# Gated expert tiles in a four-stage transformer block: tile addresses loaded in pairs, odd weights fetched by ScalarE, output scaling placed between the gating operations

## The chip, the cores and the metric

The kernel runs on one core of one Trainium2 chip. The metric is the device time of the whole program in microseconds. Three runs of the kernel before took 1420.13, 1420.41 and 1423.01 us, so the median is 1420.41 us.

## The reference, cut to what matters

The program computes a block of four stages on 4 sequences of 1024 tokens with 128 channels: attention, a mixture of experts, a state-space scan, and the same mixture of experts again. Only the two mixtures of experts are touched. For each token the two best of 16 experts are chosen and their gated hidden layers (176 wide) are weighted and added; a shared layer is added too.

```python
top_vals, top_idx = jax.lax.top_k(scores, TOPK)              # TOPK = 2 of 16 experts
h = jnp.einsum('td,edh->teh', xf, w1) + b1                   # 128 -> 176
g = jnp.einsum('td,edh->teh', xf, w3) + b3
a = jax.nn.silu(h) * g
y = jnp.einsum('teh,ehd,te->td', a, w2, cw) + cw @ b2        # cw: the two weights of a token
z = jax.nn.silu(xf @ sw1 + sb1) * (xf @ sw3 + sb3) @ sw2 + sb2
return (y + z).reshape(shape)
```

## The kernel before

Each mixture of experts (`feed_forward`, run twice, tags f1 and f2) has two blocks. `route_and_share` normalizes the tokens, computes the router, gives every (token, expert) pair a slot in a table in HBM (`slots`), sorted by expert, and computes the shared layer. At its end VectorE works out, for 80 tiles of 128 slots, which expert each tile belongs to (`keep.expert`) and at which slot it starts (`keep.source`), L1374 to L1376.

`experts` (L1387) then walks over the 80 tiles. The order of work is written out by hand for each engine, and semaphores tie the engines together:

- SyncE (L1418 to L1430) reads the expert's number of tile i into a register (L1422), issues the DMA of the expert's first-layer weights, 128 x 372 floats, into a ring of 8 (L1423), issues the DMA of the tile's rows `xs`, 128 x 130 floats, into a ring of 12 (L1428), and reads the next tile's start (L1430). A weight slot comes free with the semaphore `a` (the gated hidden tile is complete), a row slot when the tile's output has been scattered.
- TensorE runs three things in each turn i: the transposition of tile i (L1464, called T here), the three hidden matmuls of tile i-1 (L1473 to L1475, called H: first half of w1, the remainders of w1 and w3, first half of w3), a read of the expert's number (L1476), and the output matmuls of tile i-3 (L1484, called Y, two matmuls in fp32, x4 in the trace).
- ScalarE copies the transposed tile from PSUM (L1495) and computes the two Silu pieces of the tile before it (L1503, L1504).
- VectorE, in turn i, makes the two pieces of the gated hidden tile `aT` of tile i (L1524 and L1527, which raises `a`) and then scales the output of tile i-2 out of PSUM into `y` (L1534). `aT` is double-buffered: L1524 of tile i waits until Y of tile i-2 is done (`y_ps`), and Y of tile j+1 waits until `y` of tile j has been taken.
- GpSimd scatters each `y` to HBM by an indirect DMA (L1447).

The semaphore `h` is raised once for each tile, after the third hidden matmul:

```python
nc.tensor.matmul(h[:, 1, :], w[:, P:2 * P], xsT[:, j % 2, :], start=True, stop=True).then_inc(s["h"], 1)
```

After the 80 tiles the scattered outputs are loaded back in four pieces, the two outputs of each token are added (GpSimd) and the sum is added to x (VectorE, L1539).

Of the kernel before, what the change touches and what calls it, by code (L numbers as in the profile page):

```python
# [1088 lines left out]
def route_and_share(nc, ctx, dram, keep, tag, slots_dram):  # L1089
# [177 lines left out]
    def _(dve):  # L1267
# [29 lines left out]
        for b in range(B):  # L1297
# [50 lines left out]
            if b + 1 == B:  # L1348
# [26 lines left out]
                v.tensor_copy(keep.source[:, :], first_f[:, :])  # L1375
# [11 lines left out]
def experts(nc, ctx, dram, keep, tag, slots_dram, parted_dram, out):  # L1387
# [9 lines left out]
    aT = sb("aT", [P, 2, 2, P])  # L1397
# [14 lines left out]
    def _(sp):  # L1412
# [5 lines left out]
        first = sp.value_load(keep.source[0:1, 0:1], min_val=0, max_val=SLOTS - P)  # L1418
        for i in range(N):
            if i >= W_RING:  # L1420
                sp.wait_ge(s["a"], i - W_RING + 1)
            e = sp.value_load(keep.expert[0:1, i:i + 1], min_val=0, max_val=E - 1)  # L1422
            sp.dma_start(w13[:, i % W_RING, :], keep.w13[bass.ds(e * P, P), :]).then_inc(w_in[i % W_RING], 16)  # L1423
            r = i % XS_RING
            if i >= XS_RING:
                j = i - XS_RING
                sp.wait_ge(sent[j % Y_RING], 16 * (j // Y_RING + 1))
# [26 lines left out]
    def _(pe):  # L1454
# [4 lines left out]
        for i in range(N + 3):  # L1459
# [5 lines left out]
            if 1 <= i <= N:  # L1465
# [7 lines left out]
                nc.tensor.matmul(h[:, 0, :], w[:, 0:P], xsT[:, j % 2, :], start=True, stop=True)  # L1473
                nc.tensor.matmul(h[0:LOW + FH, 2, :], w[:, 2 * P:HIDDEN], xsT[:, j % 2, :], start=True, stop=True)
                nc.tensor.matmul(h[:, 1, :], w[:, P:2 * P], xsT[:, j % 2, :], start=True, stop=True).then_inc(s["h"], 1)  # L1475
                which[j] = nc.tensor.value_load(keep.expert[0:1, j:j + 1], min_val=0, max_val=E - 1)  # L1476
            if 3 <= i:
                j = i - 3
                e = which.pop(j)
                pe.wait_ge(s["a"], j + 1)  # L1480
                if j >= 1:
                    pe.wait_ge(s["y"], j)
                for c in range(2):
                    mm = nc.tensor.matmul(ps[:, 1, 0:D], aT[:, j % 2, c, :], w2[:, bass.ds(e * (2 * D) + c * D, D)],  # L1484
                                          start=(c == 0), stop=(c == 1))
                mm.then_inc(s["y_ps"], 1)

    @block.scalar
    def _(act):
# [20 lines left out]
    def _(dve):  # L1510
# [6 lines left out]
        for i in range(N + 2):  # L1517
            if i < N:
# [30 lines left out]
def feed_forward(nc, ctx, dram, keep, tag, slots_dram, parted_dram, out=None):  # L1549
# [221 lines left out]
```

## Time and profile before

| what | value |
|---|---|
| median of 3 runs | 1420.41 us |
| the profiled execution's own time | 1415.28 us |
| its span in the trace | 1413.6 us |
| TensorE busy | 1076.6 us (76%) |
| VectorE busy | 880.1 us (62%) |
| ScalarE busy | 653.6 us (46%) |
| GpSimd busy | 451.6 us (32%) |

The span is what the trace covers of one execution; 1.7 us lie around it. PE is TensorE, PEld its weight loads, DVE VectorE, ACT ScalarE, POOL GpSimd, SP SyncE; a q behind the name (SPq, ACTq) marks instructions of that engine's sequencer, such as register work and DMA issues, which aren't counted as busy. In the tile names, f1e_ and f2e_ are the two expert blocks, `w` read from HBM is the expert's first-layer weights, and `ps` is PSUM.

### The profile page before, as it was taken

The numbers are of one execution on the slowest core, as the hardware profiler recorded it, in microseconds if no ns is written. First come the engines' busy times: TensorE is split into PE (matmuls) and PEld (weight loads), VectorE is DVE, ScalarE is ACT, GpSimd is POOL, SyncE is SP. The second block draws the span as 40 slices with busy tenths as digits, with TensorE's granted clock in tenths as the row PEclk, the third lists the DMA queues.
The fourth block names the chain that finished last, engine by engine and source line by source line (L and its number), as shares of the span: only waits on it lengthen the run. The fifth ranks groups of instructions, "written<-read, shape, count | busy, mean of one in ns | idle before, by whom it ended". The sixth has DMA issues, their size and how long they took to land. (4 is left out here: it accounts for less than half of the span.)

```text
span 1413.6 us, 23865 instructions
## 1 busy us (share of the span) xinstructions
PE 1076.6 (76%) x7000; PEld 632.5 (45%) x7000; DVE 880.1 (62%) x2533; ACT 653.6 (46%) x1301; POOL 451.6 (32%) x556
## 2 busy tenths in 40 slices
PE   4754799999999999988797476775375983777671
PEld 3533344444444444425464365564234653556550
DVE  4896978888888888834566244443636672444442
ACT  5553056666666666664561244443302630444440
POOL 1244012112221122210177244443300574343444
PEclk8786589999999999999899699998667996999996
DMA  2024223322332223200013355554200122555556
GB/s 73 22 68 123 41 48 65 55 37 37 75 59 51 50 61 62 51 17 3 12 52 81 89 145 141 140 144 119 87 0 1 41 70 67 139 139 140 146 139 189
DMA packets 118631, 108.84 MB, mean 77 GB/s; under 512 B 32117, under 2 KB 104102, under 8 KB 118474
## 3 DMA queue, kind: packets, MB, share of 16 engines
q1 hardware_dynamic: 109034, 87.76, 26.5%
q0 software_dynamic: 9216, 19.02, 4.0%
q8 instruction: 61, 1.00, 0.3%
q10 hardware_dynamic: 256, 0.53, 0.2%
q14 instruction: 64, 0.52, 0.1%
HBM read 79.40 MB, written 33.64 MB: 80 GB/s over the span
## 5 line engine op out<-in xcount | busy, mean ns | idle before, releaser
L906 DVE TENSOR_REDUCE b_mx<-b_ps_sm 128x1 f32<-128x512 f32 (+3 forms) x768 | 380.2, 551 | 64.6 <-PE b_ps_sm L822 36.2
L785 ACT ACTIVATE b_probs<-b_ps_sm 128x1024 f32<-128x1024 f32 (+3 forms) x384 | 290.8, 808 | 197.4 <-PE b_ps_sm L860 196.8
L838 PE MATMUL b_ps_o<-b_probs,v 128*9 128x512 f32 (+3 forms) x1536 | 161.9, 494 | 0.5 <-POOL b_probs L766 0.3
L766 POOL TENSOR_SCALAR_AFFINE_SELECT b_probs<-b_probs 128x512 f32<-128x512 f32 x128 | 81.2, 635 | 202.9 <-ACT b_probs L785 202.9
L818 PE MATMUL b_ps_sm<-b_k_stack,b_q_stack 72*128 72x512 bf16 (+1 forms) x480 | 144.0, 341 | 1.2
L1447 POOL DMA_INDIRECT parted<-f1e_y,f1e_xs x80 | 76.6, 957 | 125.3 <-DVE f1e_y L1534 125.3
L1447 POOL DMA_INDIRECT parted<-f2e_y,f2e_xs x80 | 76.6, 957 | 125.2 <-DVE f2e_y L1534 125.2
L822 PE MATMUL b_ps_sm<-b_maskneg,b_ident_b 128*128 128x128 bf16 x512 | 114.8, 230 | 0.0
L860 PE MATMUL b_ps_sm<-b_q_stack,b_k_stack 75*128 75x512 bf16 (+1 forms) x480 | 110.5, 327 | 0.0
L1151 POOL DMA_INDIRECT slots<-f2rows,f2slot x64 | 63.2, 988 | 120.4 <-DVE f2slot L1341 101.2
L818 PE MATMUL b_ps_sm<-k_stack,q_stack 72*128 72x512 bf16 (+3 forms) x288 | 89.7, 361 | 10.8 <-POOL b_maskneg L740 9.8
L818 PEld LDWEIGHTS b_ps_sm<-b_k_stack,b_q_stack 72*128 72x128 bf16 x480 | 45.6, 100 | 107.8 <-DVE b_mx L906 70.1
L1524 DVE SCALAR_TENSOR_TENSOR f2e_aT<-f2e_ps,f2e_w,f2e_sil 128x128 f32<-128x128 f32 x80 | 28.1, 351 | 102.9 <-PE f2e_ps L1484 73.4
L1524 DVE SCALAR_TENSOR_TENSOR f1e_aT<-f1e_ps,f1e_w,f1e_sil 128x128 f32<-128x128 f32 x80 | 28.1, 351 | 102.3 <-PE f1e_ps L1484 77.8
L1151 POOL DMA_INDIRECT slots<-f1rows,f1slot x64 | 63.7, 995 | 70.0 <-ACT f1rows L1235 50.8
L1484 PE MATMUL f1e_ps<-w,f1e_aT 128*128 x320 | 59.5, 311 | 32.0 <-DVE f1e_y L1534 30.4
L1484 PE MATMUL f2e_ps<-w,f2e_aT 128*128 x320 | 57.7, 304 | 27.9 <-DVE f2e_y L1534 24.5
L860 PE MATMUL b_ps_sm<-q_stack,k_stack 75*128 75x512 bf16 (+3 forms) x288 | 68.4, 335 | 3.2 <-ACT b_probs L785 1.7
L751 POOL CAST b_max_parts<-b_top 128x32 bf16<-128x32 f32 x32 | 6.7, 209 | 196.4 <-DVE b_top L912 195.4
L1484 PEld LDWEIGHTS f1e_ps<-w,f1e_aT 128*128 128x128 f32 x320 | 44.5, 200 | 46.4 <-issue 46.4
L1495 ACT COPY f2e_xsT<-f2e_ps 128x128 f32<-128x128 f32 x80 | 21.3, 266 | 90.9 <-PE f2e_ps L1464 90.5
L822 PEld LDWEIGHTS b_ps_sm<-b_maskneg,b_ident_b 128*128 128x128 bf16 x512 | 52.5, 102 | 22.2 <-issue 3.7
(314 smaller groups left out, 2086.1 us busy)
## 6 DMA issues: line engine op xcount, KB each, us to landing
f1e_w<-w SPq DMA_DIRECT2D x80, 186.0 KB, 2.4
f2e_w<-w SPq DMA_DIRECT2D x80, 186.0 KB, 2.4
b_k_stack<-k_parts SPq DMA_DIRECT2D x30, 192.0 KB
b_q_stack<-q_parts SPq DMA_DIRECT2D x90, 64.0 KB
f1e_xs<-slots SPq DMA_DIRECT2D x80, 65.0 KB
f2e_xs<-slots SPq DMA_DIRECT2D x80, 65.0 KB
f1e_back<-parted SPq DMA_DIRECT2D x4, 1024.0 KB, 9.4
f2e_back<-parted SPq DMA_DIRECT2D x4, 1024.0 KB, 9.4
```

Of the source, the lines that this page charges most:

```text
L766: nc.gpsimd.affine_select(out=blk, in_=blk, compare_op=ALU.is_ge, fill=0.0, base=0, pattern=[[0, G], [1, P]], channel_multiplier=-1).then_ ...
L785: nc.scalar.activation(probs[:, i % 3, 2 * hp:2 * hp + 2, 0:w], ps_s[:, hp, :, 0:w], ACT.Exp, scale=SCALE).then_inc(s["exp"], 1)
L818: mm = nc.tensor.matmul(out, q_stack[r][0:KROWS, j, qt * P:(qt + 1) * P], k_stack[r][0:KROWS, j, c:c + keys], start=True, stop=not on_diag ...
L822: mm = nc.tensor.matmul(out[:, keys - P:keys], ident_b[:, :], maskneg[:, :], start=False, stop=True, skip_group_check=True)
L838: mm = nc.tensor.matmul(ps_o[32 * j:32 * j + HD + 1, lo - hf * HALFQ:HALFQ], keep.v[:, b * NT + kb, g * G + j, :], probs[:, i % 3, j, 0:w] ...
L860: mm = nc.tensor.matmul(ps_s[:, hp, jj, 0:w], k_stack[r][0:SROWS, j, kb * P:(kb + 1) * P], q_stack[r][0:SROWS, j, lo:lo + w], start=True, ...
L906: nc.vector.tensor_reduce(mx[:, u % 2, c // HALFQ, j * NT + qt:j * NT + qt + 1], ps_sm[:, bank_of[at], 0:keys], AX_X, ALU.max).then_inc(s[ ...
L1151: nc.gpsimd.indirect_dma_start(out=slots_dram, out_offset=bass.IndirectOffsetOnAxis(ap=keep.slot[:, k, t:t + 1], axis=0), in_=keep.rows[:, ...
L1447: nc.gpsimd.indirect_dma_start(out=parted_dram, out_offset=bass.IndirectOffsetOnAxis(ap=where, axis=0), in_=y[:, i % Y_RING, :], in_offset ...
L1484: mm = nc.tensor.matmul(ps[:, 1, 0:D], aT[:, j % 2, c, :], w2[:, bass.ds(e * (2 * D) + c * D, D)], start=(c == 0), stop=(c == 1))
L1495: nc.scalar.copy(xsT[:, i % 2, :], ps[:, 0, 0:P]).then_inc(s["xT"], 1)
L1524: v.scalar_tensor_tensor(out=aT[:, i % 2, 0, :], in0=h[:, 1, :], scalar=bias[:, 1:2], in1=sil[:, i % 2, 0, :], op0=ALU.add, op1=ALU.mult)
```

## The change

In `route_and_share` the two index tables become one more: `keep.plan` holds, for each pair of tiles, both starts and both weight rows (expert times 128). In `experts`, SyncE reads the four numbers of a pair by one instruction, without the checks of their bounds, and issues the even tile's weights and the rows of both tiles. ScalarE issues the odd tiles' weights: the first two ahead of its loop, and then one after the Silu pieces of every second turn, five tiles ahead. `aT` gets a third buffer, so that L1524 (now L1541) waits for Y of tile i-3. VectorE's scaling of the output (L1534, now L1548) moves between the two gating operations. `h` is raised by each of the three hidden matmuls, so that the first Silu waits for the first of them alone.

```diff
-                v.tensor_copy(keep.source[:, :], first_f[:, :])
+                v.tensor_copy(keep.plan[:, :, 0:2], first_f[:, :].rearrange("p (m i) -> p m i", i=2))
+                v.tensor_scalar(keep.plan[:, :, 2:4], expert_f[:, :].rearrange("p (m i) -> p m i", i=2), float(P), None, ALU.mult)
...
+W_AHEAD = 5
+A_RING = 3
...
-        first = sp.value_load(keep.source[0:1, 0:1], min_val=0, max_val=SLOTS - P)
-        for i in range(N):
-            if i >= W_RING:
-                sp.wait_ge(s["a"], i - W_RING + 1)
-            e = sp.value_load(keep.expert[0:1, i:i + 1], min_val=0, max_val=E - 1)
-            sp.dma_start(w13[:, i % W_RING, :], keep.w13[bass.ds(e * P, P), :]).then_inc(w_in[i % W_RING], 16)
...
-            sp.dma_start(xs[:, r, :], slots_dram[bass.ds(first, P), :]).then_inc(xs_in[r], 16)
-            if i + 1 < N:
-                first = sp.value_load(keep.source[0:1, i + 1:i + 2], min_val=0, max_val=SLOTS - P)
+        for m in range(N // 2):
+            _, (first, second, row, _) = nc.values_load_multi_w_load_instructions(
+                keep.plan[0:1, m, :], engines=[sp.engine], min_val=0, max_val=SLOTS - P,
...
+            if 2 * m >= W_RING:
+                sp.wait_ge(s["a"], 2 * m - W_RING + 1)
...
+            sp.dma_start(w13[:, 2 * m % W_RING, :], keep.w13[bass.ds(row, P), :]).then_inc(w_in[2 * m % W_RING], 16)
+            for i, at in ((2 * m, first), (2 * m + 1, second)):
...
+                sp.dma_start(xs[:, r, :], slots_dram[bass.ds(at, P), :]).then_inc(xs_in[r], 16)
...
-                nc.tensor.matmul(h[:, 0, :], w[:, 0:P], xsT[:, j % 2, :], start=True, stop=True)
-                nc.tensor.matmul(h[0:LOW + FH, 2, :], w[:, 2 * P:HIDDEN], xsT[:, j % 2, :], start=True, stop=True)
+                nc.tensor.matmul(h[:, 0, :], w[:, 0:P], xsT[:, j % 2, :], start=True, stop=True).then_inc(s["h"], 1)
+                nc.tensor.matmul(h[0:LOW + FH, 2, :], w[:, 2 * P:HIDDEN], xsT[:, j % 2, :], start=True, stop=True).then_inc(s["h"], 1)
...
     def _(act):
+        def fetch(n):
+            row = nc.scalar.value_load(keep.plan[0:1, n // 2, 3:4], min_val=0, max_val=(E - 1) * P)
+            if n >= W_RING:
+                act.wait_ge(s["a"], n - W_RING + 1)
+            nc.scalar.dma_start(w13[:, n % W_RING, :], keep.w13[bass.ds(row, P), :]).then_inc(w_in[n % W_RING], 16)
+
+        for n in range(1, W_AHEAD, 2):
+            fetch(n)
...
-                    act.wait_ge(s["h"], i - 1)
+                    act.wait_ge(s["h"], 3 * (i - 1))
...
-                act.wait_ge(s["h"], j + 1)
+                act.wait_ge(s["h"], 3 * j + 1)
...
+                act.wait_ge(s["h"], 3 * j + 2)
                 nc.scalar.activation(sil[LOW:LOW + FH, j % 2, 1, :], h[0:FH, 2, :], ACT.Silu, bias=bias[0:FH, 2:3]).then_inc(s["sil"], 1)
+            if (i + W_AHEAD) % 2 and i + W_AHEAD < N:
+                fetch(i + W_AHEAD)
...
                 dve.wait_ge(s["sil"], 2 * i + 1)
-                if i >= 2:
-                    dve.wait_ge(s["y_ps"], i - 1)
...
-                v.scalar_tensor_tensor(out=aT[:, i % 2, 0, :], in0=h[:, 1, :], scalar=bias[:, 1:2],
+                dve.wait_ge(s["h"], 3 * i + 3)
+                if i >= A_RING:
+                    dve.wait_ge(s["y_ps"], i - A_RING + 1)
+                v.scalar_tensor_tensor(out=aT[:, i % A_RING, 0, :], in0=h[:, 1, :], scalar=bias[:, 1:2],
                                        in1=sil[:, i % 2, 0, :], op0=ALU.add, op1=ALU.mult)
-                dve.wait_ge(s["sil"], 2 * i + 2)
-                v.scalar_tensor_tensor(out=aT[low, i % 2, 1, :], in0=h[low, 2, :], scalar=bias[low, 3:4],
-                                       in1=sil[low, i % 2, 1, :], op0=ALU.add, op1=ALU.mult).then_inc(s["a"], 1)
             if 2 <= i:
...
                 v.tensor_scalar(y[:, j % Y_RING, :], ps[:, 1, 0:D], xs[:, j % XS_RING, D + 1:D + 2], None,
                                 ALU.mult).then_inc(s["y"], 1)
+            if i < N:
+                dve.wait_ge(s["sil"], 2 * i + 2)
+                v.scalar_tensor_tensor(out=aT[low, i % A_RING, 1, :], in0=h[low, 2, :], scalar=bias[low, 3:4],
+                                       in1=sil[low, i % 2, 1, :], op0=ALU.add, op1=ALU.mult).then_inc(s["a"], 1)
```

The first place is SyncE's queue in the middle of the first expert block; ISA rows are register work. This is one tile before:

```order
L1422 TENSOR_LOAD f1expert
L1422 ISA x2
L1423 ISA
L1423 DMA f1e_w<-w 128x372
L1428 ISA
L1428 DMA f1e_xs<-slots 128x130
L1430 TENSOR_LOAD f1source
L1430 ISA x2
```

And this is a pair of tiles now:

```order
L1422 TENSOR_LOAD f1plan
L1429 ISA
L1429 DMA f1e_w<-w 128x372
L1435 ISA
L1435 DMA f1e_xs<-slots 128x130
L1435 ISA
L1435 DMA f1e_xs<-slots 128x130
```

A pair took four register loads, each with its checks, and four DMA issues; it takes one register load and three DMA issues now.

The second place is ScalarE's queue in the same block, where two turns stood like this before:

```order
L1495 COPY f1e_xsT<-f1e_ps 128x128
L1503 ACTIVATE f1e_sil<-f1e_ps,f1e_w 128x128
L1504 ACTIVATE f1e_sil<-f1e_ps,f1e_w 48x128
L1495 COPY f1e_xsT<-f1e_ps 128x128
L1503 ACTIVATE f1e_sil<-f1e_ps,f1e_w 128x128
L1504 ACTIVATE f1e_sil<-f1e_ps,f1e_w 48x128
```

And two turns now:

```order
L1508 COPY f1e_xsT<-f1e_ps 128x128
L1516 ACTIVATE f1e_sil<-f1e_ps,f1e_w 128x128
L1518 ACTIVATE f1e_sil<-f1e_ps,f1e_w 48x128
L1496 TENSOR_LOAD f1plan
L1496 ISA x2
L1499 ISA
L1499 DMA f1e_w<-w 128x372
L1508 COPY f1e_xsT<-f1e_ps 128x128
L1516 ACTIVATE f1e_sil<-f1e_ps,f1e_w 128x128
L1518 ACTIVATE f1e_sil<-f1e_ps,f1e_w 48x128
```

The register load and the DMA issue of an odd tile's weights stand behind the second Silu of every second turn, and ahead of the next copy.

The third place is VectorE's queue there, before:

```order
L1524 SCALAR_TENSOR_TENSOR f1e_aT<-f1e_ps,f1e_w,f1e_sil 128x128
L1527 SCALAR_TENSOR_TENSOR f1e_aT<-f1e_ps,f1e_w,f1e_sil 48x128
L1534 TENSOR_SCALAR f1e_y<-f1e_ps,f1e_xs 128x128
L1524 SCALAR_TENSOR_TENSOR f1e_aT<-f1e_ps,f1e_w,f1e_sil 128x128
L1527 SCALAR_TENSOR_TENSOR f1e_aT<-f1e_ps,f1e_w,f1e_sil 48x128
```

And now:

```order
L1541 SCALAR_TENSOR_TENSOR f1e_aT<-f1e_ps,f1e_w,f1e_sil 128x128
L1548 TENSOR_SCALAR f1e_y<-f1e_ps,f1e_xs 128x128
L1552 SCALAR_TENSOR_TENSOR f1e_aT<-f1e_ps,f1e_w,f1e_sil 48x128
L1541 SCALAR_TENSOR_TENSOR f1e_aT<-f1e_ps,f1e_w,f1e_sil 128x128
L1548 TENSOR_SCALAR f1e_y<-f1e_ps,f1e_xs 128x128
```

The scaling stands one operation earlier. TensorE's queue keeps its order.

## Rows read from the trace of the kernel before

**Rows 1.** Groups of the two expert blocks: first and last weight DMA, first and last scaling.
```profile
L1423 SPq DMA_DIRECT2D f1e_w<-w x80: 332/333/367, 789.2 to 970.4; - x80
L1423 SPq DMA_DIRECT2D f2e_w<-w x80: 332/333/464, 1193.3 to 1375.4; - x80
L1534 DVE TENSOR_SCALAR f1e_y<-f1e_ps,f1e_xs x80: 350/351/352, 802.4 to 981.5; 128x128 f32<-128x128 f32 x80
L1534 DVE TENSOR_SCALAR f2e_y<-f2e_ps,f2e_xs x80: 350/351/353, 1205.8 to 1385.7; 128x128 f32<-128x128 f32 x80
L1464 PE MATMUL f2e_ps<-ident,f2e_xs x80: 272/328/473, 1196.1 to 1378.0; 128*128 128x128 f32 x80
```

**Rows 2.** Timeline of SyncE's queue, second expert block: start us, us, instruction.
```profile
1239.36 1.13 SPq L1428 DMA_DIRECT2D f2e_xs<-slots  x1
1241.85 0.33 SPq L1423 DMA_DIRECT2D f2e_w<-w  x1
1242.38 0.33 SPq L1428 DMA_DIRECT2D f2e_xs<-slots  x1
1244.05 0.33 SPq L1423 DMA_DIRECT2D f2e_w<-w  x1
...
```

**Rows 3.** SyncE's register load of a tile's start: ns min/median/max.
```profile
L1430 SPq TENSOR_LOAD <-f2source x79: 263/271/415, 1194.3 to 1374.1; - x79
```

**Rows 4.** Timeline of TensorE and VectorE, where SyncE was ahead: [idle before, releaser].
```profile
1285.25 0.35 DVE L1534 TENSOR_SCALAR f2e_y<-f2e_ps,f2e_xs 128x128 f32<-128x128 f32 x1
...
1285.85 0.71 PE L1484 MATMUL f2e_ps<-w,f2e_aT 128*128 x4 [0.69 <-DVE f2e_y L1534]
...
1286.39 0.27 PE L1464 MATMUL f2e_ps<-ident,f2e_xs 128*128 128x128 f32 x1
...
1286.50 0.39 PE L1473 MATMUL f2e_ps<-f2e_xsT,f2e_w 128*128 128x128 f32 x2
...
1286.67 0.35 DVE L1524 SCALAR_TENSOR_TENSOR f2e_aT<-f2e_ps,f2e_w,f2e_sil 128x128 f32<-128x128 f32 x1 [1.06 <-PE f2e_ps L1484]
...
1287.42 0.35 DVE L1534 TENSOR_SCALAR f2e_y<-f2e_ps,f2e_xs 128x128 f32<-128x128 f32 x1
```

**Rows 5.** Timeline of TensorE, where rows came late and y had been taken.
```profile
1242.09 0.40 PE L1473 MATMUL f2e_ps<-f2e_xsT,f2e_w 128*128 128x128 f32 x2
...
1242.89 0.52 PEld L1484 LDWEIGHTS f2e_ps<-w,f2e_aT 128*128 128x128 f32 x4 [0.15 <-issue]
1242.90 0.71 PE L1484 MATMUL f2e_ps<-w,f2e_aT 128*128 x4
```

**Rows 6.** Groups of ScalarE: its work for a tile, and its queue's loads and DMA issues.
```profile
L1495 ACT COPY f2e_xsT<-f2e_ps x80: 266/266/267, 1196.6 to 1378.4; 128x128 f32<-128x128 f32 x80
L1503 ACT ACTIVATE f2e_sil<-f2e_ps,f2e_w x80: 367/368/369, 1200.0 to 1380.7; 128x128 f32<-128x128 f32 x80
L1504 ACT ACTIVATE f2e_sil<-f2e_ps,f2e_w x80: 361/361/363, 1200.4 to 1381.1; 48x128 f32<-48x128 f32 x80
L1134 ACTq TENSOR_LOAD <-f2r_taken_i x4: 277/278/279, 1159.3 to 1163.0; - x4
L1135 ACTq DMA_DIRECT2D slots<-in_slot_rows x8: 532/532/676, 755.6 to 1163.7; - x8
```

**Rows 7.** Timeline of ScalarE's queue in the routing block: four loads with their four DMAs.
```profile
755.63 4.40 ACTq L1135 DMA_DIRECT2D slots<-in_slot_rows  x4
```

**Rows 8.** Timeline of GpSimd: an indirect DMA that waits for nothing but its queue.
```profile
721.53 0.96 POOL L1151 DMA_INDIRECT slots<-f1rows,f1slot  x1 [0.30 <-issue]
```

**Rows 9.** Windows: us, busy of PE, PEld, DVE, ACT, POOL, PEclk, DMA share, GB/s.
```profile
1193.00:1205.00 12.00, 5.46 (x28) 4.66 (x29) 1.42 (x4) 3.06 (x10) 0.00 (x0) 0.63 0.41 109
...
1240.00:1260.00 20.00, 14.45 (x93) 11.32 (x93) 8.72 (x25) 8.54 (x26) 8.63 (x9) 1.00 0.52 142
...
1386.00:1413.00 27.00, 0.00 (x0) 0.00 (x0) 7.00 (x5) 0.00 (x0) 11.62 (x5) 0.50 0.76 238
```

**Rows 10.** Timeline of TensorE at the lower clock, at the head of the first expert block.
```profile
794.34 0.64 PE L1473 MATMUL f1e_ps<-f1e_xsT,f1e_w 128*128 128x128 f32 x2
```

**Rows 11.** DMA issues of the page: KB each, median us to landing.
```profile
f2e_w<-w SPq DMA_DIRECT2D x80, 186.0 KB, 2.4
```

More of the change, by code:

```diff
@@ L1396, in experts @@
     sil = sb("sil", [P, 2, 2, P])
-    aT = sb("aT", [P, 2, 2, P])
+    aT = sb("aT", [P, A_RING, 2, P])
     y = sb("y", [P, Y_RING, D])
@@ L1415, in store @@
                 sp.dma_start(out[b].rearrange("(t p) d -> p t d", p=P), keep.x[:, b * NT:(b + 1) * NT, :]).then_inc(keep.stored, 16)
-        first = sp.value_load(keep.source[0:1, 0:1], min_val=0, max_val=SLOTS - P)
-        for i in range(N):
-            if i >= W_RING:
-                sp.wait_ge(s["a"], i - W_RING + 1)
-            e = sp.value_load(keep.expert[0:1, i:i + 1], min_val=0, max_val=E - 1)
-            sp.dma_start(w13[:, i % W_RING, :], keep.w13[bass.ds(e * P, P), :]).then_inc(w_in[i % W_RING], 16)
[L1424 to L1427, printed above, removed]
-            sp.dma_start(xs[:, r, :], slots_dram[bass.ds(first, P), :]).then_inc(xs_in[r], 16)
-            if i + 1 < N:
-                first = sp.value_load(keep.source[0:1, i + 1:i + 2], min_val=0, max_val=SLOTS - P)
+        for m in range(N // 2):
+            _, (first, second, row, _) = nc.values_load_multi_w_load_instructions(
+                keep.plan[0:1, m, :], engines=[sp.engine], min_val=0, max_val=SLOTS - P,
+                skip_runtime_bounds_check_because="both are sums of counts, clamped to the regions where they are made")
+            if 2 * m >= W_RING:
+                sp.wait_ge(s["a"], 2 * m - W_RING + 1)
+            row = nc.s_assert_within(row, min_val=0, max_val=(E - 1) * P,
+                                     skip_runtime_bounds_check_because="the expert's number is clamped to E - 1")
+            sp.dma_start(w13[:, 2 * m % W_RING, :], keep.w13[bass.ds(row, P), :]).then_inc(w_in[2 * m % W_RING], 16)
+            for i, at in ((2 * m, first), (2 * m + 1, second)):
+                r = i % XS_RING
+                if i >= XS_RING:
+                    j = i - XS_RING
+                    sp.wait_ge(sent[j % Y_RING], 16 * (j // Y_RING + 1))
+                sp.dma_start(xs[:, r, :], slots_dram[bass.ds(at, P), :]).then_inc(xs_in[r], 16)
         for j in range(Y_RING):
@@ L1483, in _ @@
                 for c in range(2):
-                    mm = nc.tensor.matmul(ps[:, 1, 0:D], aT[:, j % 2, c, :], w2[:, bass.ds(e * (2 * D) + c * D, D)],
+                    mm = nc.tensor.matmul(ps[:, 1, 0:D], aT[:, j % A_RING, c, :], w2[:, bass.ds(e * (2 * D) + c * D, D)],
                                           start=(c == 0), stop=(c == 1))
@@ L1517, in _ @@
         for i in range(N + 2):
+            bias = w13[:, i % W_RING, HIDDEN:WROW]
+            h = ps[:, 2 + 3 * (i % 2):5 + 3 * (i % 2), 0:P]
             if i < N:
                 dve.wait_ge(s["sil"], 2 * i + 1)
-                if i >= 2:
-                    dve.wait_ge(s["y_ps"], i - 1)
-                bias = w13[:, i % W_RING, HIDDEN:WROW]
-                h = ps[:, 2 + 3 * (i % 2):5 + 3 * (i % 2), 0:P]
-                v.scalar_tensor_tensor(out=aT[:, i % 2, 0, :], in0=h[:, 1, :], scalar=bias[:, 1:2],
+                dve.wait_ge(s["h"], 3 * i + 3)
+                if i >= A_RING:
+                    dve.wait_ge(s["y_ps"], i - A_RING + 1)
+                v.scalar_tensor_tensor(out=aT[:, i % A_RING, 0, :], in0=h[:, 1, :], scalar=bias[:, 1:2],
                                        in1=sil[:, i % 2, 0, :], op0=ALU.add, op1=ALU.mult)
-                dve.wait_ge(s["sil"], 2 * i + 2)
-                v.scalar_tensor_tensor(out=aT[low, i % 2, 1, :], in0=h[low, 2, :], scalar=bias[low, 3:4],
-                                       in1=sil[low, i % 2, 1, :], op0=ALU.add, op1=ALU.mult).then_inc(s["a"], 1)
             if 2 <= i:
@@ L1556, in feed_forward @@
     keep.expert = sb("expert", [P, SLOT_TILES], I32)
-    keep.source = sb("source", [P, SLOT_TILES], I32)
+    keep.plan = sb("plan", [P, SLOT_TILES // 2, 4], I32)
     with ExitStack() as c:
```

## The prediction

> **What bounds the kernel now.** I read the chain of waits first: its shares by line name SyncE's queue and TensorE's output matmuls, and the long chain pieces of the second expert block alternate between them. So I took the two expert blocks, the only stretch that the change touches, and asked for first and last instruction of their groups. From the first weight DMA to the start of the last scaling it is 1193.3 to 1385.7 = 192.4 us, and 789.2 to 981.5 = 192.3 us in the first block [rows 1]: 385 of the profiled 1415.28 us. The rest of the program stays as it is.
>
> Inside a block two things run at almost the same pace.
>
> First, **SyncE's queue**. Between two weight issues lie 1244.05 - 1241.85 = 2.20 us [rows 2], with no wait between them: 0.53 us from the weight issue to the issue of the rows, and 1.67 us from there to the next weight issue. The latter holds one more issue (0.53) and two register loads of 0.27 [rows 3] with their checks, (1.67 - 0.53) / 2 = 0.57 us for each load. A tile is thus 2 x 0.53 + 2 x 0.57 = 2.20 us. Over the block the pace is worse: 1375.4 - 1193.3 = 182.1 us for 79 steps, against 79 x 2.20 = 173.8 us. The missing 8.3 us are hiccups of the queue such as the issue that took 1.13 instead of 0.33 us [rows 2]; since SyncE is never far ahead, each one and each late landing goes straight through.
>
> Second, **a loop of VectorE and TensorE**. Where SyncE was for once ahead, one tile took 1287.42 - 1285.25 = 2.17 us [rows 4]: the scaling starts, 0.60 us later Y of the next tile starts, 0.82 us later the first gating operation starts (it waited for Y to free `aT`), and 0.75 us later, behind both gating operations, the next scaling. 0.60 + 0.82 + 0.75 = 2.17.
>
> So whoever removes only one of the two gains next to nothing. The change attacks both.
>
> **SyncE's share.** A pair of tiles now costs one register load and three issues: 3 x 0.53 + 0.57 = 2.16 us, 1.08 us for a tile (the load has no checks, but reads four numbers: the trace has no such load, so 0.27 us is its lower bound and four single loads with checks, 2.28 us, its upper; I take 0.57, one load as it stands, since the queue shows one instruction). Even the upper bound gives 3.87 / 2 = 1.94 us for a tile. SyncE then runs ahead until its rings stop it, so its hiccups and slow landings are covered by several tiles of lead. What holds it is then the ring of weights (8) and that of rows (12). A row slot comes free when its scatter has landed: that is about 10 us after its transposition at the new pace, some 7 tiles, plus 3 us for the new rows, 9 of 12. A weight slot is asked for five tiles ahead on ScalarE, about 7.4 us at the new pace, against a landing of 2.4 us [rows 11]. Neither binds.
>
> **The loop's share.** With three buffers of `aT`, the first gating operation no longer waits for the Y just done, and the scaling stands right behind it. The loop of Y and scaling becomes 0.82 + 0.60 = 1.42 us [rows 4]. What stands next is TensorE itself. Y to T is 1286.39 - 1285.85 = 0.54 us, T to H 0.11 us [rows 4], and H to Y is 1242.90 - 1242.09 = 0.81 us where Y had nothing to wait for, 0.15 of it the sequencer's issue time behind its own register load [rows 5]. Turn of TensorE: 0.54 + 0.11 + 0.81 = **1.46 us**. As it exceeds 1.42 us by 0.04 only, and VectorE's first gating operation now stands between two scalings, I take 1.50 us for a tile and 1.42 to 1.75 us as the bounds.
>
> **ScalarE's share.** Its own work of a tile is 0.27 + 0.37 + 0.36 us [rows 6], about 1.09 with the gaps. Every second turn it gets a register load and a DMA issue. Four such pairs in the routing block lasted 4.40 us [rows 7], 1.10 each with an issue of 0.53 us [rows 6]; the weight issue takes 0.33 us on SyncE [rows 1], so I price the fetch at 1.10 - 0.20 = 0.90 us. It starts while the second Silu still runs (the load is the queue's work, the Silu the engine's), which hides up to 0.36 us. A pair of turns is 2 x 1.09 + 0.90 - 0.36 = 2.72 us, 1.36 for a tile, and 1.54 if nothing is hidden. The semaphore wait in the fetch is for the gating of a tile that the Silu ahead of it has already waited for, and costs nothing. What is queued behind the fetch is the next copy: T is ready 0.3 us after its start, and the copy is needed a full turn later by H. The first Silu of the tile behind it may come 0.3 us late every second turn, and VectorE has the time until the next Y. Here the Trainium skill speaks differently: the page "DMA: Bandwidth & Descriptors", section "Latency and other measured facts", puts a register load from memory at some 600 ns at least; the trace has 0.28 us [rows 6]. By the page a fetch would be 0.32 us dearer, and a tile on ScalarE 1.52 us, the same as I take for the whole. The trace decides.
>
> **GpSimd and the DMA engines.** The scatter takes 0.96 + 0.30 = 1.26 us when nothing holds it [rows 8], below 1.50. A tile moves its bytes at a DMA share of 0.52 while it lasts 2.20 us [rows 9], that is 1.14 us of all 16 engines; at 1.50 us the share becomes 0.76, which is what the reloading at the end of the block reaches [rows 9]. This cover is thin. The added semaphore increments ride on matmuls that are there anyway, the larger clearing of `aT` and the second small table operation lie in front of a wait for the first rows; I cost them at nothing, and at 0.5 us in each block if uncovered.
>
> **The sum** for one block: first rows 2.8 us after the first DMA (1193.3 to 1196.1) [rows 1]; 79 turns of 1.50 = 118.5 us; from the last T to the last scaling it was 1385.7 - 1378.0 = 7.7 us [rows 1], now 0.11 + 0.81 + 3 x 1.46 + 0.82 = about 6.0 us. The head runs at the lower clock: the mean granted clock of its 12 us is 0.63 [rows 9], and the two passes of L1473 take 0.64 us there and 0.39 at the full one [rows 4, 10]. A turn then costs some 1 us more, for two to three turns: 2.5 us. For hiccups of the queues that remain on the path (TensorE's, VectorE's, ScalarE's) I take half of SyncE's 8.3 us, 4.1. Together 2.8 + 118.5 + 6.0 + 2.5 + 4.1 = 133.9 us in place of 192.4: 58.5 us less, and 117 us in both blocks. Against the profiled 1415.28 us that gives 1298.3; the median of the runs lies 5.1 us over the profiled one, so I say **1303 us**. With 1.42 us, no hiccups and no slow head a block is 121.0 us, 143 us less in all: 1278.
>
> **Rivals.**
> - *TensorE's sequencer (14%).* The register load L1476 is taken up when H has been issued, and H now often waits for nothing earlier, so the gap of 0.15 us in front of Y could be the whole load with its checks, or ScalarE's fetch could push the Silus so far that VectorE scales late. For it speaks that all three loops lie within 0.1 us; against it the row without a wait, which has the load in it already [rows 5]. A turn becomes 1.46 + 0.27 = 1.73 us: 0.23 x 79 x 2 = 36 us above the forecast, 1339.
> - *The DMA engines (13%).* The Trainium skill has a rule that speaks against the second edit: "DMA: Bandwidth & Descriptors", section "Issuing engines are not separate DMA queues", says that transfers issued on several engines interleave on the same 16 DMA engines, and that one saves only the issue time, usually small beside the transfer. As a mechanism of this kernel: if the row reads, the weights and the scatters can't be packed denser than a share of 0.65, between today's 0.52 and 0.76 [rows 9], a tile costs 1.14 / 0.65 = 1.75 us, 0.25 x 79 x 2 = 40 us above the forecast, 1343. For it: the descriptors are small (1488 and 520 bytes) while those of the 0.76 are larger. Against it: the rings are deep, and SyncE's issue time of 2.20 us is today more than the 1.14 us of transfer.
> - *The pair load does not do what it says (4%).* If the one instruction costs as much as four, SyncE stays the bound at 1.94 us for a tile plus its 8.3 us of hiccups: 0.44 x 79 + 4 = 39 us a block, 1381.
> - *Slower (3%).* ScalarE's fetch becomes the bound: its issue waits in order, and nothing behind it starts. It decides the time from the point at which a pair on ScalarE exceeds today's 2 x 182.1 / 79 = 4.61 us [rows 1], that is from a fetch of 4.61 - 2.18 + 0.36 = 2.8 us, three times what the rows show; at 3.5 us a pair is 5.3 us, 0.7 x 40 x 2 = 56 us over today less some 10 us from head and tail: 1466. The longest issue on ScalarE was 0.68 us [rows 6].
>
> **The numbers.** The forecast holds 66% with a range of its own of 1280 to 1322; the two rivals above it hold 27%, around 1340. The range of 1276 to 1348 takes in the lower bound and these two, and leaves out the last two rivals and a little at either end. About 0.2% (2.8 us) is what a measurement of this kernel can tell from no change. All but the last rival and a remainder are faster: faster 0.95, same 0.02, slower 0.03.
>
> **What would show it.** Right: weight issues of SyncE (now L1429) one to a pair, some 3.0 us apart, with waits for `aT` in front; starts of T some 1.5 us apart over the whole block, with no waits for rows after the first few; H to Y again 0.8 us, Y to T 0.54; a DMA share near 0.76 in the blocks, and about 134 us from first weight DMA to last scaling. Wrong: idle time of TensorE in front of T or H that ends with a DMA (the transfers), H to Y above 1 us (the sequencer), the L1541 group waiting for the Silus behind a long fetch (ScalarE), or a pair load above 1 us.

## The result and the profile after

| | before | changed |
|---|---|---|
| median | 1420.27 us (4 runs) | 1266.76 us (4 runs) |
| lowest to highest | 1418.3 to 1423.01 | 1265.33 to 1268.52 |
| profiled execution, its span | 1415.28, 1413.6 | 1267.3, 1265.5 |

The ratio is 0.8919, 95% interval 0.8899 to 0.8938. The forecast was 1303 us with a range of 1276 to 1348: the direction and the account of the two bounds were right, but the turn that stands behind them was priced too long, and the gain of 153.5 us was larger than the range allowed (117 us forecast).

The first and last instructions of the two expert blocks, which answer to [rows 1] (groups of one line: ns min/median/max, first and last start):

```profile
L1429 SPq DMA_DIRECT2D f1e_w<-w x40: 332/333/356, 788.5 to 894.8; - x40
L1429 SPq DMA_DIRECT2D f2e_w<-w x40: 332/333/366, 1118.8 to 1224.4; - x40
L1548 DVE TENSOR_SCALAR f1e_y<-f1e_ps,f1e_xs x80: 342/350/353, 798.9 to 908.2; 128x128 f32<-128x128 f32 x80
L1548 DVE TENSOR_SCALAR f2e_y<-f2e_ps,f2e_xs x80: 340/350/352, 1128.9 to 1237.8; 128x128 f32<-128x128 f32 x80
L1469 PE MATMUL f2e_ps<-ident,f2e_xs x80: 272/272/474, 1122.3 to 1232.2; 128*128 128x128 f32 x80
```

A block now takes 119.7 and 119.0 us in place of 192.3 and 192.4. That is 146 of the 148 us that the span lost; the other 2 us lie in front of, between and behind the blocks. The chain that ended last (part 4 of the page, shares of the span by engine) was led by SyncE's queue before:

```profile
SPq 6%; issue 3%; PE 2%; DMA 2%; DVE 2%; POOL 0%; DVEq 0%; ACT 0%
```

Now TensorE leads it, and SyncE's queue has dropped out:

```profile
PE 9%; DMA 1%; DVE 0%; POOL 0%; SPq 0%; issue 0%; DVEq 0%
```

One turn in the middle of the second block, from the timeline (start us, us, instruction, [idle before, releaser]), answers to [rows 4]:

```profile
1180.61 0.71 PE L1489 MATMUL f2e_ps<-w,f2e_aT 128*128 x4
...
1181.15 0.27 PE L1469 MATMUL f2e_ps<-ident,f2e_xs 128*128 128x128 f32 x1
...
1181.26 0.39 PE L1478 MATMUL f2e_ps<-f2e_xsT,f2e_w 128*128 128x128 f32 x2
...
1181.35 0.35 DVE L1548 TENSOR_SCALAR f2e_y<-f2e_ps,f2e_xs 128x128 f32<-128x128 f32 x1
...
1181.95 0.71 PE L1489 MATMUL f2e_ps<-w,f2e_aT 128*128 x4
...
1182.70 0.35 DVE L1548 TENSOR_SCALAR f2e_y<-f2e_ps,f2e_xs 128x128 f32<-128x128 f32 x1 [0.17 <-PE f2e_ps L1489]
```

Read it twice. Over TensorE: Y to T 0.54, T to H 0.11, H to Y 1181.95 - 1181.26 = 0.69 us, together 1.34. And the loop over VectorE: Y to scaling 1182.70 - 1181.95 = 0.75, scaling to Y 1181.95 - 1181.35 = 0.60, together 1.35. Both sums run from one Y to the next, so they have to agree, and do not tell which of the two sets the pace; the experiment with two output banks below does. From the first T to the last it is 109.9 us for 79 turns, 1.39 each.

The windows of the block (us, busy of PE, PEld, DVE, ACT, POOL, PEclk, DMA share, GB/s) answer to [rows 9]:

```profile
1118.00:1130.00 12.00, 6.85 (x37) 6.54 (x38) 3.53 (x10) 4.11 (x13) 0.50 (x1) 0.57 0.70 195
1150.00:1180.00 30.00, 29.72 (x239) 27.95 (x239) 22.67 (x65) 19.93 (x65) 20.74 (x22) 1.00 0.82 228
1180.00:1210.00 30.00, 29.95 (x241) 28.18 (x240) 22.94 (x66) 20.24 (x66) 20.66 (x23) 1.00 0.85 237
```

The DMA engines were 0.52 busy before and are 0.82 to 0.85 busy now, at 228 to 237 GB/s; no row of the kernel before shows that share with this mix of 1488 and 520 byte rows and scatters. SyncE's queue shows how far it has come off the path: its free-running pair takes 1143.63 - 1141.67 = 1.96 us against 2.7 us that TensorE needs for two tiles, and even an issue pair of 1.62 us does no harm:

```profile
1141.67 0.33 SPq L1429 DMA_DIRECT2D f2e_w<-w  x1
1142.18 0.85 SPq L1435 DMA_DIRECT2D f2e_xs<-slots  x2
1143.63 0.34 SPq L1429 DMA_DIRECT2D f2e_w<-w  x1
1144.15 1.62 SPq L1435 DMA_DIRECT2D f2e_xs<-slots  x2
```

### The profile page after: what moved, and what is told of

Read it like the earlier page. It is cut to its first block and busy times, and to the rows that moved or that the text cites. A ratio compares the mean times of both kernels' runs of the same rounds, so it can differ in the third digit from the quotient of the medians.

```text
span 1265.5 us, 23231 instructions
## 1 busy us (share of the span) xinstructions
PE 1036.2 (82%) x7000; PEld 625.6 (49%) x7000; DVE 880.9 (70%) x2535; ACT 642.9 (51%) x1301; POOL 451.2 (36%) x556
## 5 line engine op out<-in xcount | busy, mean ns | idle before, releaser
L818 PEld LDWEIGHTS b_ps_sm<-k_stack,q_stack 72*128 72x128 bf16 x288 | 28.2, 103 | 73.1 <-DVE b_mx L906 42.7
L1489 PE MATMUL f1e_ps<-w,f1e_aT 128*128 x320 | 56.4, 299 | 2.4 <-DVE f1e_y L1548 2.0
L860 PEld LDWEIGHTS b_ps_sm<-b_q_stack,b_k_stack 75*128 75x128 bf16 x480 | 40.3, 98 | 25.0 <-ACT b_probs L785 3.4
L221 POOL TENSOR_TENSOR a_parts<-a_xnT,a_parts 128x512 bf16<-128x512 f32 x16 | 21.1, 1319 | 85.5 <-ACT a_parts L349 85.0
```

Of the source, the lines that this page charges most:

```text
L221: nc.gpsimd.tensor_tensor(parts[:, n, j % 2, 2, :], r, parts[:, n, j % 2, 1, :], ALU.subtract).then_inc(done, 1)
L818: mm = nc.tensor.matmul(out, q_stack[r][0:KROWS, j, qt * P:(qt + 1) * P], k_stack[r][0:KROWS, j, c:c + keys], start=True, stop=not on_diag ...
L860: mm = nc.tensor.matmul(ps_s[:, hp, jj, 0:w], k_stack[r][0:SROWS, j, kb * P:(kb + 1) * P], q_stack[r][0:SROWS, j, lo:lo + w], start=True, ...
L1489: mm = nc.tensor.matmul(ps[:, 1, 0:D], aT[:, j % A_RING, c, :], w2[:, bass.ds(e * (2 * D) + c * D, D)], start=(c == 0), stop=(c == 1))
```

## The experiments

The ratios are to runs of the kernel before on the same chip (its medians lay between 1416.27 and 1420.27 us). The experiments ran on other chips than the changed kernel, so rows that differ by a few us are to be compared by their ratios. In short:

| kernel | median us | ratio to before, 95% interval | turn, us |
|---|---|---|---|
| changed | 1266.76 | 0.8919 [0.8899, 0.8938] | 1.39 |
| queues only | 1396.52 | 0.9829 [0.9801, 0.9857] | 2.15 |
| engines only | 1415.2 | 0.9982 [0.9965, 1.0] | 2.33 |
| all weights on SyncE | 1266.35 | 0.8928 [0.8902, 0.8953] | 1.38 |
| single loads | 1315.65 | 0.9271 [0.9247, 0.9296] | 1.67 |
| scaling last | 1281.97 | 0.9052 [0.9032, 0.9072] | 1.48 |
| two gating buffers | 1320.21 | 0.9316 [0.9295, 0.9337] | 1.71 |
| one signal for H | 1272.12 | 0.8985 [0.8964, 0.9006] | 1.43 |
| two output banks | 1259.87 | 0.8897 [0.8874, 0.892] | 1.37 |
| banks packed, one output bank | 1267.36 | 0.8925 [0.8905, 0.8944] | 1.38 |
| rows read half again more often | 1268.37 | 0.8932 [0.8914, 0.8951] | 1.39 |
| two output banks, SyncE's weights | 1261.57 | 0.889 [0.8873, 0.8907] | 1.36 |
| engines only, load ahead (one run) | 1409.73 | not taken | 2.32 |
| changed, load ahead | 1290.92 | 0.9102 [0.9085, 0.9118] | 1.53 |
| two output banks, load ahead | 1257.78 | 0.8863 [0.8842, 0.8885] | 1.32 |
| SyncE's weights, load ahead | 1289.48 | 0.9091 [0.9072, 0.9109] | 1.54 |

(The turn is the time from first to last transposition of the second block, over 79.)

**The two halves of the change.** Queues only: the new SyncE and ScalarE queues with TensorE, VectorE and ScalarE's loop as before (the second gating operation stands right behind the first again).

```diff
-A_RING = 3
+A_RING = 2
...
-                    act.wait_ge(s["h"], 3 * (i - 1))
+                    act.wait_ge(s["h"], i - 1)
...
-            if i < N:
-                dve.wait_ge(s["sil"], 2 * i + 2)
-                v.scalar_tensor_tensor(out=aT[low, i % A_RING, 1, :], in0=h[low, 2, :], scalar=bias[low, 3:4],
```

> Only the queue part of the change: paired load on SyncE, odd weights on ScalarE. Two gating buffers, the order of VectorE and one signal for each tile's hidden matmuls are as before. Theory (two bounds of nearly equal pace): the loop output matmuls - gating - scaling stays at 2.17 us a tile, only SyncE's hiccups vanish, so a block is about 3.5 + 79 x 2.17 + 7.7 = 183 us in place of 192 and the time about 1400 us. Rival (the queues alone made the gain): 1270 to 1330 us.

It took 1396.52 us. Behind the first two tiles rows never come late, and the old loop is there in nearly every turn: its median turn is 2.17 us, the block 183.2 us.

Engines only is the reverse: everything of the change but the queues.

> Only the engine part: three gating buffers, scaling between the gating operations, a signal from each hidden matmul; SyncE's queue as before. Theory: SyncE's 2.20 us a tile plus its hiccups stay, the last tile ends some 2 us sooner, so about 1412 to 1418 us; rows come late again, so the hidden-to-output gap of TensorE is 0.81 us. Rival (the loop alone was the bound): 1270 to 1330 us.

1415.2 us, a gain of some 2 us that its interval hardly separates from nothing. TensorE waits for rows in 64 of the second block's 80 turns, and the median gap from H to Y is 0.81 us, as expected. So one half gave 21 us, the other 2 us, and both together 153.5 us: each half alone uncovers the other bound.

**What of the queues counts.** All weights on SyncE drops ScalarE's fetches:

```diff
+                if i % 2:
+                    if i >= W_RING:
+                        sp.wait_ge(s["a"], i - W_RING + 1)
+                    sp.dma_start(w13[:, i % W_RING, :], keep.w13[bass.ds(odd, P), :]).then_inc(w_in[i % W_RING], 16)
...
-        for n in range(1, W_AHEAD, 2):
-            fetch(n)
...
-            if (i + W_AHEAD) % 2 and i + W_AHEAD < N:
-                fetch(i + W_AHEAD)
```

> The changed kernel, but SyncE issues the odd tiles' weights too. SyncE's pair is then one load (about 0.35 us) and four issues of 0.53 us, 2.5 us, 1.25 a tile, below TensorE's 1.35. Theory: within 1% of the changed kernel, 1265 to 1280 us, what is above it being SyncE's hiccups. Rival (ScalarE's second queue is what makes the transfers dense enough): above 1300 us, with TensorE waiting for weights or rows.

1266.35 us: no difference from the changed kernel. ScalarE's share of the weights is worth nothing at this pace, and costs nothing either. Here the rule of the Trainium skill that spoke against that edit ("DMA: Bandwidth & Descriptors", section "Issuing engines are not separate DMA queues") agrees with the run: issuing on a second engine saves issue time alone, and that had become free by the paired load.

Single loads keeps ScalarE's fetches and gives SyncE its three loads with checks back:

```diff
-            _, (first, second, row, _) = nc.values_load_multi_w_load_instructions(
-                keep.plan[0:1, m, :], engines=[sp.engine], min_val=0, max_val=SLOTS - P,
+            row = sp.value_load(keep.plan[0:1, m, 2:3], min_val=0, max_val=(E - 1) * P)
...
+                at = sp.value_load(keep.plan[0:1, m, i % 2:i % 2 + 1], min_val=0, max_val=SLOTS - P)
```

> The changed kernel, but SyncE reads each of the pair's three numbers by a load of its own, with its check. A pair is 3 x 0.57 + 3 x 0.53 = 3.3 us, 1.65 a tile, above TensorE's 1.35. Theory: SyncE bounds again, a block is about 25 us longer, 1310 to 1325 us, and TensorE's hidden-to-output gap is 0.81 us again since its turns now wait for rows. Rival (loads are hidden by the lead of the rings): no change, 1267 us.

1315.65 us, inside the expectation, with a turn of 1.67 us: SyncE's price of 0.57 for a load and 0.53 for an issue holds, three of each giving 3.3 us where its timeline has 1167.10 - 1163.82 = 3.28 us from one pair's weight issue to the next. The second part of the expectation failed in size: the median gap from H to Y is 0.75 us in the second block (0.71 in the first), not 0.81, since TensorE here alternates between catching up and waiting. In the turns that do wait for rows it is 0.81 us again (median of 13 in the middle of the block), in the others 0.73.

**What of the engines counts.** Scaling last moves the second gating operation back ahead of the scaling, with three buffers kept:

```diff
+            if i < N:
+                dve.wait_ge(s["sil"], 2 * i + 2)
+                v.scalar_tensor_tensor(out=aT[low, i % A_RING, 1, :], in0=h[low, 2, :], scalar=bias[low, 3:4],
...
             if 2 <= i:
                 j = i - 2
                 dve.wait_ge(s["y_ps"], j + 1)
```

> The changed kernel with the scaling behind both gating operations again, three buffers kept. Theory (the loop output matmuls - scaling - output matmuls binds, together with TensorE's stream): the scaling then stands behind the second gating operation, which waits for the second Silu, so it starts some 0.25 us later in each turn: 1.55 to 1.65 us a tile, 1295 to 1310 us. Rival (TensorE's stream alone binds): 1.35 us and 1267 us.

1281.97 us, 15 us above the changed kernel, less than expected (at least 1295): the turn is 1.48 us. Two buffers:

```diff
-A_RING = 3
+A_RING = 2
```

> The changed kernel with two gating buffers: the first gating operation waits for the output matmuls just done and the scaling stands behind it. The loop is 0.82 + 0.37 + 0.60 = 1.79 us a tile, 0.44 more than now, 79 x 2 x 0.44 = 70 us: about 1337 us. Rival (the third buffer is not needed once the scaling has moved): 1267 us.

1320.21 us in place of 1337, median turn 1.70. The chain is as said, one buffer short of the changed kernel, but the three steps are 0.84, 0.27 and 0.59 us in its timeline:

```profile
1201.18 0.71 PE L1489 MATMUL f2e_ps<-w,f2e_aT 128*128 x4 [0.22 <-DVE f2e_y L1548]
...
1202.02 0.35 DVE L1541 SCALAR_TENSOR_TENSOR f2e_aT<-f2e_ps,f2e_w,f2e_sil 128x128 f32<-128x128 f32 x1 [0.70 <-PE f2e_ps L1489]
1202.29 0.34 DVE L1548 TENSOR_SCALAR f2e_y<-f2e_ps,f2e_xs 128x128 f32<-128x128 f32 x1
...
1202.88 0.71 PE L1489 MATMUL f2e_ps<-w,f2e_aT 128*128 x4 [0.22 <-DVE f2e_y L1548]
```

The scaling starts 0.27 us after the gating operation of 0.35 us, so the two operations of VectorE overlap by some 0.08 us; I had taken 0.37. One signal for H:

```diff
-                act.wait_ge(s["h"], 3 * j + 1)
+                act.wait_ge(s["h"], j + 1)
...
-                act.wait_ge(s["h"], 3 * j + 2)
...
-                dve.wait_ge(s["h"], 3 * i + 3)
```

> The changed kernel with one signal after the third hidden matmul, so the first Silu starts 0.42 us later. Theory: the Silus have slack of about a turn's third, the first gating operation comes later and may push the scaling behind it: between no change and 0.2 us a tile, 1267 to 1300 us. Rival (the signals are a term of their own): above 1300 us.

1272.12 us: the finer signals are worth 5 us. So of the engine half, counted from the changed kernel down, the third buffer carries 53 us, the order 15 and the signals 5. These are differences of medians from different chips; by the ratios they are 56, 19 and 9 us, so the ranking is shown and the sizes to some 4 us. They do not add up to the 130 us that the whole engine half is worth on top of the queues (1396.52 to 1266.76), since each was taken out alone.

**What bounds the changed kernel.** Two output banks lets Y alternate between PSUM banks 1 and 6, so that it no longer waits for the scaling of the tile before. For the free bank the first hidden block and the remainders share one.

```diff
-                if j >= 1:
-                    pe.wait_ge(s["y"], j)
+                if j >= 2:
+                    pe.wait_ge(s["y"], j - 1)
...
-                    mm = nc.tensor.matmul(ps[:, 1, 0:D], aT[:, j % A_RING, c, :], w2[:, bass.ds(e * (2 * D) + c * D, D)],
+                    mm = nc.tensor.matmul(ps[:, 1 + 5 * (j % 2), 0:D], aT[:, j % A_RING, c, :], w2[:, bass.ds(e * (2 * D) + c * D, D)],
```

> The changed kernel with the output matmuls alternating between two PSUM banks, so that they need not wait for the scaling of the tile before; to free a bank the first hidden block and the remainders share one, and the first Silu waits for the second hidden matmul (0.22 us later). Theory (the loop output matmuls - scaling at 0.75 + 0.60 = 1.35 us binds, TensorE's stream would allow about 1.31): 1.31 us a tile, 79 x 2 x 0.04 = 6 us less, about 1260 us. Rival (TensorE's stream binds at 1.35): no change, 1267 us.

1259.87 us, with a median turn of 1.31 us in the first block and 1.32 in the second. One turn in its timeline, 1171.73 - 1170.42 = 1.31 us from Y to Y, with no wait in it:

```profile
1170.42 0.71 PE L1489 MATMUL f2e_ps<-w,f2e_aT 128*128 x4
1170.96 0.27 PE L1469 MATMUL f2e_ps<-ident,f2e_xs 128*128 128x128 f32 x1
1171.07 0.39 PE L1478 MATMUL f2e_ps<-f2e_xsT,f2e_w 128*128 128x128 f32 x2
...
1171.73 0.71 PE L1489 MATMUL f2e_ps<-w,f2e_aT 128*128 x4
```

Its control, with the packing alone:

> The control for the two output banks: the hidden blocks packed into fewer banks and the first Silu 0.22 us later, but the output matmuls in one bank and waiting for the scaling as in the changed kernel. Theory: 1267 to 1271 us, so that the alternation alone is worth 8 to 11 us. Rival (the packing made the gain): 1260 us.

1267.36 us, as the changed kernel, and its median turn is 1.34 us in both blocks, as there. The intervals of the two ratios overlap a little, so the times of these two kernels alone do not separate them. What does is the turn in the traces, and a pair of kernels that ran on one chip: two output banks with all weights on SyncE (the last of the next group) took 1259.5 to 1263.98 us there, 1261.57 in the median, and this control 1263.9 to 1269.99. So the loop from Y over the scaling to Y was what bound the changed kernel at 1.34 to 1.35 us, and TensorE's own turn (Y to T 0.54, T to H 0.11, H to Y now 0.67 where it was 0.69, medians of the second block) stood at 1.31 to 1.32, 0.03 us behind it.

**The DMA engines.** For every second tile the rows are read once more into a spare buffer:

```diff
+                if i % 2 == 0:
+                    n = i // 2
+                    if n >= 2:
+                        sp.wait_ge(s[f"spare{n % 2}"], 16 * (n // 2))
+                    sp.dma_start(spare[:, n % 2, :], slots_dram[bass.ds(at, P), :]).then_inc(s[f"spare{n % 2}"], 16)
```

> The changed kernel, and for every second tile the 65 KB of rows are read once more into a spare buffer. SyncE's pair is then one load and four issues, about 2.5 us, which the kernel with all weights on SyncE has shown to be hidden. The transfers of a tile grow by a tenth, 1.15 to about 1.27 us of all 16 engines, against a turn of 1.35 us. Theory (the transfers are under the cover of the turn): no change, 1264 to 1272 us, at a DMA share above 0.9. Rival (the 16 engines are full at the share of 0.85): each tile is paced by them, 1.39 / 0.85 x 1.27 / 1.15 or so, 1.5 us a tile and about 1285 us or more.

1268.37 us at this share (windows, columns as above):

```profile
1150.00:1180.00 30.00, 29.88 (x240) 28.01 (x240) 22.86 (x66) 20.09 (x66) 20.76 (x22) 1.00 0.91 263
```

No change at 0.91 and 263 GB/s: the transfers of the changed kernel are still covered. Two output banks without ScalarE's fetches:

> Two output banks, and all weights issued by SyncE, none by ScalarE. Theory: as with two output banks, 1256 to 1261 us; ScalarE without the fetches may make its turns more even, so rather at the lower end. Rival (at 1.31 us a tile SyncE's 1.25 us leave no lead, so its hiccups show): 1262 us or more.

1261.57 us; between the expected 1256 to 1261 and the rival's 1262 or more this decides nothing, and the kernel is not told apart from two output banks at 1259.87.

**The register load of TensorE.** The engines-only kernel, where rows come late, with the read of the expert's number (L1481 of the changed kernel) moved ahead of the wait for the rows:

```diff
         for i in range(N + 3):
+            if 1 <= i <= N:
+                which[i - 1] = nc.tensor.value_load(keep.expert[0:1, i - 1:i], min_val=0, max_val=E - 1)
             if i < N:
...
-                which[j] = nc.tensor.value_load(keep.expert[0:1, j:j + 1], min_val=0, max_val=E - 1)
```

> The engines-only kernel (SyncE as before, rows come late) with TensorE's read of the expert's number moved ahead of the wait for the rows. Theory: in the kernel before the read began when the late rows let the hidden matmuls go, and its 0.7 us with checks ended after them; moved ahead of the wait it is hidden, so the hidden-to-output gap falls from 0.81 to about 0.69 us. The time stays at SyncE's pace, about 1415 us. Rival (the gap is fixed issue time in front of the output matmuls): the gap stays at 0.81 us.

A single run took 1409.73 us; whether the edit gained some us over the expected 1415 is not shown by it. The gap from H to Y fell as said, and Y itself lasts 0.61 in place of 0.71 us:

```profile
1241.16 0.39 PE L1476 MATMUL f2e_ps<-f2e_xsT,f2e_w 128*128 128x128 f32 x2
...
1241.84 0.61 PE L1486 MATMUL f2e_ps<-w,f2e_aT 128*128 x4
```

0.68 us from H to Y, against 0.81 in [rows 5]; the medians of the second block are 0.67, and 0.81 in engines only. The same edit on the changed kernel:

> The changed kernel with TensorE's read of the expert's number ahead of the wait for the rows. Theory (the load and the register work behind it sit in the turn: 0.1 us within the output matmuls and a little in front of them): output matmuls to scaling 0.65 in place of 0.75 us, so the loop with the scaling is 1.25 us, TensorE's own turn 0.67 + 0.44 + 0.11 = 1.22 us; then GpSimd's 1.26 us for a scatter is next. A turn of 1.26 to 1.28 us, 79 x 2 x 0.08 = 13 us less: about 1254 us. Rival (TensorE's array binds at 1.31 or more): 1260 to 1267 us.

This expectation went wrong: 1290.92 us, 24 us slower than the changed kernel where 13 us less was expected. Its chain of waits (start us, us, what):

```profile
1180.77 0.45 PE f2e_ps L1490 x4
1181.21 0.06 issue
1181.27 0.30 PE f2e_ps L1471
1181.58 0.28 PE f2e_ps L1480 x2
1181.86 0.22 PE f2e_ps L1481 x2
1182.08 0.22 PE f2e_ps L1482 x2
1182.30 0.45 PE f2e_ps L1490 x4
```

Y is 0.1 us shorter, but the transposition (L1471) takes 0.30 us in the chain in place of the 0.11 from T to H in the changed kernel, with issue time ahead of it. My reading is that the sequencer works in order: it stands at Y until the scaling is done, and only then comes to the load, which now lies in front of T. Y to T became 0.66 us (median), and the turn 0.73 + 0.66 + 0.14 = 1.53. In its old place the load runs while the array works off H. The test of this reading is the same edit with two output banks, where the sequencer need not stand at Y for the scaling just ahead:

> The same with the output matmuls alternating between two banks. Theory: the loop was at 1.25 us already and GpSimd's scatter at 1.26 us is next, so nothing more than e12, 1250 to 1256 us. Rival (the loop with the scaling is still the bound): 1245 us or less.

1257.78 us, the lowest median here, though above the expected 1250 to 1256. Y to T is 0.45 us in the median, not 0.66: the 24 us are gone, as the reading wants. The median turn is 1.31 us from T to T and 1.28 from scaling to scaling. GpSimd is then at its own pace in most turns (timeline; 70% of the second block's scatters start within 1.27 us of the one before):

```profile
1151.62 0.96 POOL L1452 DMA_INDIRECT parted<-f2e_y,f2e_xs  x1 [0.30 <-DVE f2e_y L1548]
1152.88 0.96 POOL L1452 DMA_INDIRECT parted<-f2e_y,f2e_xs  x1 [0.30 <-DVE f2e_y L1548]
```

1.26 us from one scatter to the next, the pace of [rows 8]. Against two output banks alone (1259.87) the intervals overlap, so the 2 us are not shown. And without ScalarE's fetches:

> All weights issued by SyncE, and TensorE's read moved ahead. SyncE's pair is 1 load and 4 issues, 2.45 to 2.5 us, 1.24 a tile, against a turn of 1.26: no lead, so its hiccups and late landings show. Theory: 1258 to 1266 us, slower than the same kernel with ScalarE's fetches by 4 to 10 us. Rival (SyncE still has a lead): 1254 us.

1289.48 us, not the expected 1258 to 1266, but as the kernel it differs from (1290.92). At its turn of 1.54 us SyncE has all the lead it wants, so the question that it was made for stays open.

## Why the prediction was right and wrong

**Two bounds of nearly equal pace: right.** 2.20 us of SyncE beside 2.17 us of the loop, and the halves alone gave 21 and 2 us. **The queue's price: right** in its effect. A free pair is 1.96 us, not 2.16, since the load of four numbers takes 0.30 us and has no checks; with single loads the price per load reproduced the time. **ScalarE's fetch under cover: right** in its effect, as the kernel without it takes the same time; it could also have been left out. **The DMA rival**: named a cap at a share of 0.65; the share went to 0.85 and to 0.91 with added traffic. **The pair load not doing what it says, and the slower case**: neither came.

**The step that failed is the turn of TensorE, and the margin on top of it**: "Turn of TensorE: 0.54 + 0.11 + 0.81 = 1.46 us", from which I took 1.50 and bounds of 1.42 to 1.75. It measured 1.34 in the changed kernel, where Y also waits for the scaling, and 1.31 with two output banks, where it does not. The 0.81 us from H to Y was read at turns in which the rows came late [rows 5]. There the sequencer gets past the wait for the rows only when they land, and then the load's issue time follows H into the open. This is the register load in the turn of [rows 5], whose H starts at 1242.09 us and whose Y starts at 1242.90 (one line, first and last start):

```profile
L1476 PEldq TENSOR_LOAD <-f2expert x1: 300/300/300, 1242.0 to 1242.0; - x1
L1476 PEldq FUSED_REGOPS  x1: 151/151/151, 1242.4 to 1242.4; - x1
L1476 PEldq SEQ_ASSERT  x1: 18/18/18, 1242.6 to 1242.6; - x1
```

In the changed kernel the load is further ahead of H. This is L1481 in the turn whose H starts at 1179.92 us and whose Y starts at 1180.61:

```profile
L1481 PEldq TENSOR_LOAD <-f2expert x1: 308/308/308, 1179.7 to 1179.7; - x1
L1481 PEldq FUSED_REGOPS  x1: 151/151/151, 1180.1 to 1180.1; - x1
L1481 PEldq SEQ_ASSERT  x1: 18/18/18, 1180.3 to 1180.3; - x1
```

In the middle of the second block the load starts 0.22 us ahead of H there, and only 0.05 us ahead in the turns of engines only that wait for rows (medians); so its checks end 0.17 us later against H, and Y comes 0.14 us later (0.81 against the 0.67 of two output banks, where the load has its old place). The kernel with the load moved ahead of late rows shows it the other way round: 0.68 us with nothing else moved on TensorE. So a stall that belonged to the lateness was carried into a kernel from which I had removed the lateness. The first rival, the sequencer's, made the same mistake larger. **The order was wrong with it**: TensorE's turn was said to stand above the loop of Y and scaling (1.46 against 1.42 us), and the two output banks show it below (1.31 against 1.34 to 1.35).

**The loop's price was off too.** I had 0.82 + 0.60 = 1.42 us; it is 0.75 + 0.60. The 0.82 was the distance from Y to the first gating operation [rows 4], another instruction than the one now in the loop. With two buffers, where that operation again waits for Y, it is 0.84; to the scaling it is 0.75. Hence the lower bound of 1.42 us for the turn was no bound.

**In numbers**, for the second block, forecast and measured: head to the first T 2.8 and 3.5; 79 turns with slow head and hiccups 118.5 + 2.5 + 4.1 = 125.1 and 109.9; tail 6.0 and 5.6; together 133.9 and 119.0. Of the 15.2 us in the turns, 79 x (1.50 - 1.35) = 11.9 are the turn and 3.3 the slow head and the hiccups, which came to 109.9 - 79 x 1.35 = 3.3 us in place of 6.6. Both blocks: 29 us. The rest of the miss is the 5.1 us that I added because the median of before lay above its profiled execution; the median after lies 0.5 us below its own (1266.76 and 1267.3), and 2 us are in the other stretches. 29 + 5.6 + 2 gives the 36 us between 1303 and 1267.

**The range** ended at 1276 because all its bounds were stacked on that lower bound of 1.42 us, and on a transfer of the full offset between profiled and other runs.

## What to carry to other kernels

When two chains run at almost the same pace, price the edits together: alone they returned 21 and 2 us here, together 153.5. When the change removes a wait, do not take the next bound's steps from turns that show this wait: in-order sequencer work that lies bare behind a late operand is covered once the operand is early, and moving it elsewhere can bare it again (24 us lost here). A pair of instructions has its own distance; take the step from the very pair that will stand in the new loop, or lower the bound to the engine's streaming rate, 0.11 us a pass here.

## What the runs showed of the hardware

- A register load of four numbers takes 0.30 us on SyncE, where one number took 0.27 (medians). With its checks and the gaps a load of one number costs SyncE's queue 0.57 us in the kernel before and 0.56 in single loads ((3.28 - 3 x 0.53) / 3). The load itself is well below the 600 ns that the Trainium skill names as the floor ("DMA: Bandwidth & Descriptors", section "Latency and other measured facts"); the loads in these traces have medians of 0.26 to 0.30 us, the longest single one 0.63.
- Transfers of 186 and 65 KB in rows of 1488 and 520 bytes, with scatters between, ran at 263 GB/s and a share of 0.91 without slowing the kernel.
- Y's four passes last 0.71 us with the expert's number read behind H and 0.61 with it read a turn part earlier; that the register work between the two output matmuls is what falls out was not tried by itself.
